# A four-layer graph network on one core: merged register loads, later sums in layer 3, layer 2's one-hot columns through ScalarE

## The chip, the core and the metric

One core of a Trainium2 chip runs the whole program. The metric is the device time of one execution in microseconds (us), as the median of several runs. TensorE is written PE (PEld is its weight load), VectorE DVE, ScalarE ACT, GpSimd POOL, SyncE SP.

## The reference, cut to what matters

Four residual graph layers follow each other over 6250 nodes with 256 features and 100000 edges sorted by destination. Layer 1 is a normalised sum over edges, layer 2 an attention with 8 heads whose scores are a dot product per edge, layer 3 a GAT block whose scores are a sum of three numbers per head. Layers 2 and 3 share one pattern:

```python
scores = jnp.einsum('ehd,ehd->eh', q[dst], k[src] + ep[:, None, :]) * scale      # layer 2
alpha = leaky_relu(a_src[src] + a_dst[dst] + a_edge)                            # layer 3
m = jax.ops.segment_max(scores, dst, num_segments=n)
ex = jnp.exp(scores - m[dst])
s = jax.ops.segment_sum(ex, dst, num_segments=n)
out = jax.ops.segment_sum(ex[:, :, None] * v[src], dst, num_segments=n) / s      # per head
```

## The kernel before

The edges are walked in 832 steps (NS) of up to 128 edges that share one tile of 128 destination nodes. A step gathers its 128 source rows from DRAM with one indirect DMA, which GpSimd issues (L669 in layer 1, L1068 in layers 2 and 3), and sums them into the destination tile with one fp32 matmul, whose weights are a one-hot matrix (`sel`: edge by destination) and whose moving operand is the row times its exponential (`wgt`). Sums are kept in four PSUM banks (BANKS). After each step ACT copies the bank of the step before to `acc` (L1369, in layer 1 L799) and clears the next bank with a copy of zeros (L1334, L784). Which bank and which place that is stands in tables made at the start (`k.steps`, in `walk_tables`), and the engines read it into registers with register loads, through `offsets` (L629, the load itself is L631): four values a load, ACT with three loads for every four steps.

`attention_edges` (L955) holds layers 2 ("e2", `scored` true) and 3 ("e3"). Each engine's program is written by hand in ticks, one step a tick, 32 ticks a loop iteration (`ticks`, `body(it, u)`), and in each tick an engine does the parts whose lag falls there; semaphores tie the engines together. Sixteen steps are a group, and once a group the running maximum is carried on by a chain through DVE, PE and ACT (ticks 6 to 16 of the next group): scans (L1130 to L1177), five small matmuls (L1313 to L1329), ACT's `drop` (L1353) and at last the exponentials `ex` (L1358). At tick 32 + 2 + n DVE builds one-hot columns for four steps (L1221) and `wgt` (L1224), the latter frees four of the 32 slots of `got`, and GpSimd may gather four more. In layer 2 the key of a slot is read by L1237 (a sum with the edge part), multiplied with the query (L1250) that PE fetches with the one-hot rows `tr` (L1302), and reduced (L1255). The rows of `tr` come from DRAM as bf16 (`selt`), and ACT widens them (L1348). In layer 3 PE fetches `a_dst` from three bf16 parts, three matmuls a step (L1307).

The sum of a step follows its `wgt` by LATE = 6 ticks less two. Ahead of a group's first sum DVE multiplies the open bank with a factor `fac` (L1213), for which it waits for the sum of the step before and for ACT's clear. In layer 3 PE issues FILL = 2 matmuls on zeros (L1279) ahead of each sum (L1281). The rings `sel` and `wgt` hold 16 steps. In layer 2 they lie in the room of `x`, which is saved to DRAM before and loaded again after; in layer 3 in a tile of their own (`le_room`). Loads between stages go through `load` (L1395), which waits for all of its DMAs.

## Time and profile before

| | us |
|---|---|
| runs, median of 3 | 5547.19 (5544.95 to 5550.36) |
| the profiled execution | 5557.91 |
| its span in the trace | 5556.1 |

The trace is of the profiled execution, 10.7 us above the median. By stage, from the windows of the trace: layer 1's edges 1077 us, layer 2's 1579 us (and 42 us until the last sums are in), layer 3's 1225 us (and 46 us). Together they are 71% of the span; the rest is set-up, layer 0, projections and the feed-forward part. A row of waits names who waited, for whom, for how long in total, how often, and the longest. "issue" is time in which an engine waited for nothing that the profile shows: its queue was busy with instructions such as register loads.

### The profile page before, as it was taken

The numbers are of one execution on the slowest core, as the hardware profiler recorded it, in microseconds if no ns is written. First come the engines' busy times: TensorE is split into PE (matmuls) and PEld (weight loads), VectorE is DVE, ScalarE is ACT, GpSimd is POOL, SyncE is SP. The second block draws the span as 40 slices with busy tenths as digits, with TensorE's granted clock in tenths as the row PEclk, the third lists the DMA queues.
The fourth block names the chain that finished last, engine by engine and source line by source line (L and its number), as shares of the span: only waits on it lengthen the run. The fifth ranks groups of instructions, "written<-read, shape, count | busy, mean of one in ns | idle before, by whom it ended". The sixth has DMA issues, their size and how long they took to land. (4 is left out here: it accounts for less than half of the span.)

```text
span 5556.1 us, 101114 instructions
## 1 busy us (share of the span) xinstructions
PE 3654.7 (66%) x18328; PEld 2616.0 (47%) x18329; DVE 3300.9 (59%) x7103; ACT 2283.5 (41%) x6607; POOL 2913.2 (52%) x2871
## 2 busy tenths in 40 slices
PE   1033677777773877666666667489977777777770
PEld 0022455554552744444444444279964555555540
DVE  6434455555556588888888788362225555555559
ACT  2123445545542134444444444433334444444443
POOL 2143677777760265555555555140017666666646
PEclk9976899999886878888888898699988988888895
DMA  4321556566552465565555556200024444444431
GB/s 128 86 70 59 146 167 170 166 168 169 166 162 77 128 178 163 171 168 163 169 168 168 160 167 169 84 1 0 0 78 127 119 118 117 117 119 120 118 80 46
DMA packets 488061, 687.82 MB, mean 124 GB/s; under 512 B 196723, under 2 KB 361937, under 8 KB 487597
## 3 DMA queue, kind: packets, MB, share of 16 engines
q0 software_dynamic: 154832, 464.50, 30.5%
q1 hardware_dynamic: 333020, 221.40, 13.4%
q14 instruction: 183, 1.49, 0.1%
q8 instruction: 26, 0.43, 0.0%
HBM read 591.76 MB, written 95.43 MB: 124 GB/s over the span
## 5 line engine op out<-in xcount | busy, mean ns | idle before, releaser
L1068 POOL DMA_INDIRECT e_got<-t_kv,srct x832 | 905.6, 1088 | 674.5 <-DVE xr L1224 480.4
L1068 POOL DMA_INDIRECT e_got<-t_xp,srct x832 | 857.2, 1030 | 368.0 <-issue 239.3
L1369 ACT ACTIVATE acc<-e_sum x1664 | 646.5, 389 | 981.6 <-PE e_sum L1281 681.4
L669 POOL DMA_INDIRECT l_got<-t,srct x832 | 823.7, 990 | 253.6 <-PE l_sum L750 133.8
L750 PE MATMUL l_sum<-l_got,l_sel 128*128 128x256 f32 x1664 | 627.7, 467 | 290.6 <-DMA l_got<-t,srct 258.6
L1281 PE MATMUL e_sum<-xr 128*128 128x264 f32 x1664 | 597.4, 467 | 151.1 <-ACT e_sum L1334 110.6
L1334 ACT ACTIVATE e_sum<-e_zeros 128x264 f32 (+1 forms) x1672 | 653.6, 391 | 24.6 <-POOL e_zeros L1064 21.8
L1281 PE MATMUL e_sum<-le_room 128*128 128x264 f32 x1664 | 589.3, 440 | 0.0
L1302 PE MATMUL e_pq<-acc,xr 128*128 x1664 | 534.7, 453 | 72.9 <-DVE xr L1250 62.4
L799 ACT ACTIVATE acc<-l_sum x832 | 318.1, 382 | 539.1 <-PE l_sum L750 508.7
L1279 PE MATMUL e_sum<-e_idle 128*128 128x248 bf16 x1664 | 353.6, 299 | 244.4 <-ACT e_sum L1334 121.4
L750 PEld LDWEIGHTS l_sum<-l_got,l_sel 128*128 128x128 f32 x1664 | 284.0, 213 | 452.0 <-issue 447.9
L1281 PEld LDWEIGHTS e_sum<-xr 128*128 128x128 f32 x1664 | 319.1, 216 | 297.3 <-issue 255.1
L1302 PEld LDWEIGHTS e_pq<-acc,xr 128*128 128x128 f32 x1664 | 361.8, 229 | 204.5 <-issue 141.9
L719 DVE CAST l_turned<-l_pr 128x512 bf16<-128x512 f32 x208 | 143.8, 691 | 333.3 <-PE l_pr L768 308.5
L1063 POOL MEMSET e_idle<- 128x512 bf16 x2 | 1.0, 524 | 637.3 <-POOLq L1758 430.5
L784 ACT ACTIVATE l_sum<-l_zeros 128x256 f32 (+1 forms) x836 | 320.0, 383 | 11.5 <-POOL l_zeros L665 11.4
L1250 DVE TENSOR_TENSOR xr<-xr,e_pq 128x512 f32<-128x512 f32 x416 | 278.7, 676 | 66.8 <-PE e_pq L1302 56.6
L1237 DVE TENSOR_TENSOR xr<-e_got,xr 128x1024 f32<-128x1024 f32 x208 | 253.5, 1219 | 105.0 <-DMA e_got<-t_kv,srct 104.9
L1281 PEld LDWEIGHTS e_sum<-le_room 128*128 128x128 f32 x1664 | 292.7, 220 | 17.3 <-issue 0.3
L1279 PEld LDWEIGHTS e_sum<-e_idle 128*128 128x128 bf16 x1664 | 120.9, 103 | 365.1 <-issue 314.5
L596 PE MATMUL p_pj_t<-ident,p_pj_z 128*128 128x128 f32 x392 | 82.5, 296 | 305.4 <-ACT p_pj_z L569 303.6
(288 smaller groups left out, 6726.2 us busy)
## 6 DMA issues: line engine op xcount, KB each, us to landing
e_selt<-one_hot_rows SPq DMA_DIRECT2D x416, 128.0 KB, 2.9
l_ef<-in_edge_attr_dram SPq DMA_DIRECT2D x832, 32.0 KB
one_hot_rows<-l_turned SPq DMA_DIRECT2D x208, 128.0 KB
l_got<-t,srct POOLq DMA_INDIRECT x832
layer_edge_part<-l_ep SPq DMA_DIRECT2D x52, 256.0 KB
xr<-layer_edge_part SPq DMA_DIRECT2D x52, 256.0 KB, 3.8
e_got<-t_kv,srct POOLq DMA_INDIRECT x832
e_got<-t_xp,srct POOLq DMA_INDIRECT x832
```

The source lines that it names most:

```text
L669: pool.indirect_dma_start(got[:, t % R, :], None, table, bass.IndirectOffsetOnAxis(k.src[:, t:t + 1], 0)).then_inc(s_got[t % R], 16)
L750: nc.tensor.matmul(banks[:, ds(at[0][u % 4], D)], sel[:, u % 8, :], got[:, u % R, :], start=False, stop=True, skip_group_check=True).then_ ...
L784: clear = lambda at: nc.scalar.activation(banks[:, at], zeros[:, :], ACT.Copy).then_inc(s_clear, 1)
L799: nc.scalar.activation(k.acc[:, ds(at[1][u % 4], D)], banks[:, ds(at[0][u % 4], D)], ACT.Copy).then_inc(s_acc, 1)
L1068: pool.indirect_dma_start(got[:, t % U, :], None, table, bass.IndirectOffsetOnAxis(k.src[:, t:t + 1], 0)).then_inc(s_got[t % U // 4], 16)
L1237: nc.vector.tensor_tensor(prod[:, slot % 8:slot % 8 + 4, :].rearrange("p s (h c) -> p s h c", h=H), got[:, slot:slot + 4, 0:D].rearrange(" ...
L1250: nc.vector.tensor_tensor(two, two, pq[:, m * 512:m * 512 + 2 * D], ALU.mult).then_inc(s_mul, 1)
L1279: nc.tensor.matmul(banks[:, ds(own_bank[0][a % 4] + AW, 512 - AW)], idle[:, 0:P], idle[:, 0:512 - AW], start=False, stop=True, skip_group_ ...
L1281: nc.tensor.matmul(banks[:, ds(own_bank[0][a % 4], AW)], sel[:, a % 16, :], wgt[:, a % 16, :], start=False, stop=True, skip_group_check=Tr ...
L1302: last = nc.tensor.matmul(pq[:, 2 * n * D // 2:2 * n * D // 2 + D], one_hot, k.acc[:, ds(tile + AW, D)], start=True, stop=True)
L1334: clear = lambda at: nc.scalar.activation(banks[:, at], zeros[:, :], ACT.Copy).then_inc(s_clear, 1)
L1369: nc.scalar.activation(k.acc[:, ds(at[1][r % 4], AW)], banks[:, ds(at[0][r % 4], AW)], ACT.Copy).then_inc(s_acc, 1)
```

## The change

Four things are done at once.

1. **Tables and register loads.** `steps` is an int16 table now. The bank to evict, the place in `acc` and the bank to clear stand side by side, and ACT loads 24 values with one load for 8 steps (`evictions`). PE loads 16 values at a time, its destination tiles too. In layers 2 and 3 both load once more at the head of a loop iteration, because the lag falls inside a run of 8 or 16.
2. **Layer 3.** LATE is 24 and the rings hold 32 steps; `fac` has two buffers, and PE's matmul for the factor waits for the factor of the group before, no longer for DVE's scaling. The matmuls on zeros are gone. The three parts of `a_dst` lie side by side, so one matmul of 24 columns fetches them, and DVE adds them with a reduction (new step "parts"). The rings lie in the room of `x` there too, so `x` is saved ahead of the projection and loaded again behind the edges.
3. **Layer 2.** LATE is 8. DVE no longer builds the one-hot columns of layer 2: layer 1 builds them in bf16 anyway and now also stores them (`selb_dram`, 208 writes of 128 KB), SP loads them (208 reads of 128 KB), and ACT widens them to f32 (`s_sel`, 33 ticks behind the step). PE waits for `s_sel` besides `s_wgt`. In layer 1 DVE waits for the store of the buffer that it overwrites.
4. ACT's loop body in layer 2 shrinks from 250 rows of its program to 216; the one of layer 3 had 232. PE's in layer 3 shrinks from 422 to 209.

```diff
-OWN, CLEAR, LAST, SLOT = 0, 32, 64, 96
+EVICT, OWN, SLOT, PART = 0, 32, 64, 96
+IN_ACT, IN_PE = 8, 16
...
-ROOM = 16 * (P + AW)
-FILL = 2
...
-                v(nc.vector.tensor_scalar(own, all_j[OWN:OWN + 1, :], 0.0, None, ALU.add))
-                v(nc.vector.tensor_scalar(clear, all_j[CLEAR:CLEAR + 1, :], 2.0, None, ALU.add))
-                v(nc.vector.tensor_scalar(last, all_j[LAST:LAST + 1, :], 3.0, None, ALU.add))
-                v(nc.vector.tensor_scalar(slot, all_j[SLOT:SLOT + 1, :], float(AW), None, ALU.mult))
-                for row in (own, clear, last):
-                    v(bank(row))
...
+                evict = k.steps[EVICT:EVICT + 1, :].rearrange("p (s r) -> p r s", r=3)
...
+                v(nc.vector.tensor_scalar(own_j[:, 0, :], j_of(EVICT), 3.0, None, ALU.add))
+                v(nc.vector.tensor_scalar(own_j[:, 1, :], j_of(EVICT), 2.0, None, ALU.add))
+                v(nc.vector.tensor_scalar(own_j[:, :, :], own_j[:, :, :], BANKS - 1, 9, ALU.bitwise_and,
+                                          ALU.logical_shift_left))
+                v(nc.vector.tensor_copy(evict[:, 0, :], own_j[:, 0, :]))
+                v(nc.vector.tensor_scalar(evict[:, 1, :], j_of(EVICT), float(AW), None, ALU.mult))
+                v(nc.vector.tensor_copy(evict[:, 2, :], own_j[:, 1, :]))
+                v(nc.vector.tensor_scalar(slot, j_of(SLOT), float(AW), None, ALU.mult))
+                v(nc.vector.tensor_scalar(part, j_of(PART), float(3 * H), None, ALU.mult))
...
+def evictions(nc, k, s):
+
+    v = offsets(nc, k.steps[EVICT:EVICT + 1, ds(s * 3, 3 * IN_ACT)], mybir.EngineType.Activation, (NT - 1) * AW)
+    return [a if n % 3 == 1 else nc.s_assert_within(
+        a, 0, (BANKS - 1) * 512, skip_runtime_bounds_check_because="a bank's number, two bits") for n, a in enumerate(v)]
...
+                        sp.dma_start(k.selb_dram.ap()[:, ds(f * (4 * P), 4 * P)],
+                                     selb[:, n, :, :].rearrange("p s c -> p (s c)")).then_inc(s_put[n], 16)
...
+                        wait(dve, s_put[u // 4 % 2], (it * (U // 8) + u // 8) * 32)
...
+                        if u % IN_PE == 0:
+                            at[0] = offsets(nc, k.steps[OWN:OWN + 1, ds(t, IN_PE)], mybir.EngineType.PE, (BANKS - 1) * 512)
...
-    U, LAG, LATE = 2 * G, 40, 6
...
+    LATE, RING = (8, 16) if scored else (24, 32)
+    LAG = -(-(U + LATE + 1) // 4) * 4
...
+                    if scored and (q := quad(it, u, U - 8)):
+                        f, slot, t = q
+                        n = slot // 4 % 4
+                        wait(sp, s_sel, f - 3)
+                        sp.dma_start(selb[:, n, :], k.selb_dram.ap()[:, ds(f * (4 * P), 4 * P)]).then_inc(s_selb[n], 16)
...
-                            nc.vector.tensor_tensor(per_step(lg[:, par, :]), last_cols(par),
-                                                    per_step(pq[:, par * 512:par * 512 + FW]), ALU.add).then_inc(s_stat, 1)
+                            nc.vector.tensor_reduce(
+                                per_step(lg[:, par, :]),
+                                pq[:, par * 512:par * 512 + 3 * FW].rearrange("p (s m h) -> p s h m", m=3, h=H), AX.X,
+                                ALU.add).then_inc(s_stat, 1)
+                            own(b, "parts")
+                            nc.vector.tensor_tensor(per_step(lg[:, par, :]), per_step(lg[:, par, :]), last_cols(par),
+                                                    ALU.add).then_inc(s_stat, 1)
...
-                    if g := group(it, u, LATE, 2):
+                        nc.vector.tensor_scalar(fac[:, par, :], px[:, 192:192 + H], 1.0, None, ALU.add).then_inc(s_stat, 1)
...
-                        wait(dve, s_mm, t - 12)
+                        wait(dve, s_mm, t + 4 - RING)
+                        if not scored:
+                            nc.vector.tensor_tensor(
+                                sel[:, slot % RING:slot % RING + 4, :], k.iota[:, :].unsqueeze(1).to_broadcast([P, 4, P]),
+                                k.drel[:, ds(t, 4)].unsqueeze(2).to_broadcast([P, 4, P]), ALU.is_equal)
                         nc.vector.tensor_tensor(
-                            sel[:, slot % 16:slot % 16 + 4, :], k.iota[:, :].unsqueeze(1).to_broadcast([P, 4, P]),
-                            k.drel[:, ds(t, 4)].unsqueeze(2).to_broadcast([P, 4, P]), ALU.is_equal)
...
+                        if a % 4 == 0 and scored:
+                            pe.wait_ge(s_sel, it * QB + a // 4 + 1)
...
-                        for n in range(FILL if not scored else 0):
-                            nc.tensor.matmul(banks[:, ds(own_bank[0][a % 4] + AW, 512 - AW)], idle[:, 0:P],
-                                             idle[:, 0:512 - AW], start=False, stop=True, skip_group_check=True)
-                        nc.tensor.matmul(banks[:, ds(own_bank[0][a % 4], AW)], sel[:, a % 16, :], wgt[:, a % 16, :],
+                        nc.tensor.matmul(banks[:, ds(own_bank[0][a % IN_PE], AW)], sel[:, a % RING, :], wgt[:, a % RING, :],
...
-                            if m == 0 or u == 0:
-                                own_tile[0] = offsets(nc, k.steps[SLOT:SLOT + 1, ds(t, 4)] if scored else
-                                                      k.step_j[:, ds(t, 4)], mybir.EngineType.PE,
-                                                      (NT - 1) * AW if scored else NT - 1)
+                            if m == 0 and (slot % IN_PE == 0 or u < 4):
+                                own_tile[0] = offsets(nc, k.steps[(SLOT if scored else PART):(SLOT if scored else PART) + 1,
+                                                                  ds(t - slot % IN_PE, IN_PE)], mybir.EngineType.PE,
+                                                      (NT - 1) * AW if scored else (NT - 1) * 3 * H)
...
-                                    o = slot // G * 512 + (slot % G + n) * H
-                                    for part_ in range(3):
-                                        last = nc.tensor.matmul(pq[:, o:o + H], one_hot,
-                                                                a_dst[:, ds(tile * H + part_ * (NT * H), H)],
-                                                                start=(part_ == 0), stop=(part_ == 2))
+                                    o = slot // G * 512 + (slot % G + n) * 3 * H
+                                    last = nc.tensor.matmul(pq[:, o:o + 3 * H], one_hot, a_dst[:, ds(tile, 3 * H)],
+                                                            start=True, stop=True)
...
-                        wait(pe, s_scaled, g[0])
+                        wait(pe, s_stat, stat(g[0] - 1, "fac"))
...
+                    if scored and (q := quad(it, u, U + 1)):
+
+                        f, slot, t = q
+                        n = slot // 4 % 4
+                        act.wait_ge(s_selb[n], 16 * (it * 2 + (u - U - 1) // G + 1))
+                        wait(act, s_mm, t + 4 - RING)
+                        nc.scalar.activation(sel[:, slot % RING:slot % RING + 4, :].rearrange("p s c -> p (s c)"),
+                                             selb[:, n, :], ACT.Copy).then_inc(s_sel, 1)
...
-                        if r % 4 == 0 or u == 0:
-                            for n, row in enumerate((LAST, SLOT, CLEAR)):
-                                at[n] = offsets(nc, k.steps[row:row + 1, ds(s - r % 4, 4)], mybir.EngineType.Activation,
-                                                (NT - 1) * AW if row == SLOT else (BANKS - 1) * 512)
+                        if r % IN_ACT == 0 or u == 0:
+                            at[0] = evictions(nc, k, s - r % IN_ACT)
...
+                with nc.Block() as block:
+                    @block.sync
+                    def _(sp):
+                        sp.dma_start(k.x_dram.ap(), xrv).then_inc(s_keep3, 16)
...
                                                (w3d, None, H, None, [], lambda t: a_dst[:, ds(t * H, H)])])
-                split3(nc, a_dst[:, :], a_parts[:, :], NT * H)
-            with nc.sbuf_tensor("le_room", [P, ROOM], F32) as room:
-                attention_edges(nc, "e3", k, t_xp, 0, a_parts, room[:, :])
+                split3(nc, a_dst[:, :], a_parts[:, :])
+            with nc.Block() as block:
+                @block.sync
+                def _(sp):
+                    sp.wait_ge(s_keep3, 16)
...
-            load(nc, "ld5", [(b3[:, :], spread(bias3)), (g3[:, :], spread(gamma3)), (be3[:, :], spread(beta3))])
+            load(nc, "ld5", [(xrv, k.x_dram.ap()), (b3[:, :], spread(bias3)), (g3[:, :], spread(gamma3)), (be3[:, :], spread(beta3))])
```

Three places in the order of instructions. On ACT in layer 2, behind a widening of `selt` (L1348 before, L1380 after), three loads of four values stand before:

```order
L1346 ISA
L69 ISA
L1348 ACTIVATE xr<-e_selt 128x512
L631 ISA
L631 TENSOR_LOAD steps
L631 ISA
L631 TENSOR_LOAD steps
L631 ISA
L631 TENSOR_LOAD steps
L69 REGISTER_ALU
L1369 ISA
L1369 ACTIVATE acc<-e_sum 128x264
```

and now (L1400 evicts, L1358 clears, L1372 is the new widening of one-hot columns):

```order
L69 REGISTER_ALU
L1400 ISA
L1400 ACTIVATE acc<-e_sum 128x264
L1401 REGISTER_ALU
L1358 ISA
L1358 ACTIVATE e_sum<-xr 128x264
L1400 ISA
L1400 ACTIVATE acc<-e_sum 128x264
L1401 REGISTER_ALU
L1358 ISA
L1358 ACTIVATE e_sum<-xr 128x264
L1372 ACTIVATE xr<-e_selb 128x512
```

The loads have left this place, and one widening for four steps has come in.

On PE in layer 3, at a step whose fetch of `a_dst` follows, before and after:

```order
L631 ISA
L631 TENSOR_LOAD steps
L1274 REGISTER_ALU
L1275 REGISTER_ALU
L1279 ISA
L1279 MATMUL e_sum<-e_idle 128x248 x2
L1281 ISA
L1281 MATMUL e_sum<-le_room 128x264
L1307 ISA
L1307 MATMUL e_pq<-a_parts,e_selt 128x8
L1307 ISA
L1307 MATMUL e_pq<-a_parts,e_selt 128x8
```

```order
L1304 REGISTER_ALU
L1307 ISA
L1307 MATMUL e_sum<-xr 128x264
L1332 ISA
L1332 MATMUL e_pq<-a_parts,e_selt 128x24
L1332 ISA
L1332 MATMUL e_pq<-a_parts,e_selt 128x24
L1304 REGISTER_ALU
```

The matmuls on zeros and two of three fetching matmuls a step are gone, and the load has moved to one place in sixteen steps (and the head of an iteration).

On DVE in layer 2, between two products with the query, before and after:

```order
L1219 REGISTER_ALU
L69 ISA
L1221 ISA
L1221 TENSOR_TENSOR xr<-iota,drel 128x512
L1224 TENSOR_TENSOR xr<-e_got,e_ex 128x1056
L1255 TENSOR_REDUCE e_lg<-xr 128x32
L1080 ISA
L1237 TENSOR_TENSOR xr<-e_got,xr 128x1024
```

```order
L1245 REGISTER_ALU
L69 ISA
L1251 TENSOR_TENSOR xr<-e_got,xr 128x1056
L1282 TENSOR_REDUCE xr<-xr 128x32
L1101 ISA
L1264 TENSOR_TENSOR xr<-e_got,xr 128x1024
```

The build of one-hot columns (L1221) has left; `wgt` (L1251 now) follows directly.

## Rows read from the trace of the kernel before

**Rows 1.** Stages: span, busy PE PEld DVE ACT POOL, PE clock, DMA share, GB/s.

```profile
578.70:1655.90 1077.20, 799.56 (x3726) 557.46 (x3727) 556.18 (x1242) 539.00 (x1662) 823.65 (x832) 0.90 0.60 167
1909.00:3488.00 1579.00, 1082.28 (x3654) 718.57 (x3654) 1309.21 (x2248) 662.34 (x1905) 904.65 (x832) 0.85 0.60 169
...
4145.10:5370.20 1225.10, 911.52 (x6075) 621.01 (x6076) 640.24 (x1574) 547.00 (x1699) 857.22 (x832) 0.87 0.44 120
```

**Rows 2.** Who GpSimd waited for, layer 2, then layer 3 (us, times, longest).

```profile
POOL e_got L1068 <- DVE xr L1224: 480.4, 196, 5.8
...
POOL e_got L1068 <- issue: 239.3, 786, 0.3
POOL e_got L1068 <- DVE le_room L1224: 128.8, 46, 5.0
```

**Rows 3.** Who DVE and ACT waited for in layer 2.

```profile
DVE xr L1237 <- DMA e_got<-t_kv,srct: 102.4, 80, 9.4
...
DVE xr L1221 <- ACT e_ex L1358: 55.6, 23, 3.1
...
ACT e_drop L1353 <- DVE e_rise L1185: 300.5, 51, 8.3
...
ACT e_ex L1358 <- issue: 95.0, 23, 4.9
```

**Rows 4.** Order of time in layer 2: start, us, engine, operation, [idle before].

```profile
2610.45 1.25 DVE L1224 TENSOR_TENSOR xr<-e_got,e_ex 128x1056 f32<-128x1056 f32 x1
...
2611.97 0.94 POOL L1068 DMA_INDIRECT e_got<-t_kv,srct  x1 [2.26 <-DVE xr L1224]
...
2621.64 1.23 DVE L1237 TENSOR_TENSOR xr<-e_got,xr 128x1024 f32<-128x1024 f32 x1 [1.67 <-DMA e_got<-t_kv,srct]
...
2626.81 0.69 DVE L1221 TENSOR_TENSOR xr<-iota,drel 128x512 f32<-128x512 f32 x1 [2.36 <-ACT e_ex L1358]
```

**Rows 5.** The page's groups: busy us, mean ns | idle before.

```profile
L1281 PE MATMUL e_sum<-le_room 128*128 128x264 f32 x1664 | 589.3, 440 | 0.0
...
L1221 DVE TENSOR_TENSOR xr<-iota,drel 128x512 f32<-128x512 f32 x208 | 141.2, 679 | 56.0 <-ACT e_ex L1358 56.0
L1348 ACT ACTIVATE xr<-e_selt 128x512 f32<-128x512 bf16 x208 | 129.6, 623 | 29.3 <-PE e_pq L1302 26.3 <-DMA e_selt<-one_hot_rows 2.9
```

**Rows 6.** Register loads of ACT (4 values) and DVE (1): min/median/max ns.

```profile
L631 ACTq TENSOR_LOAD <-steps x2022: 309/479/917, 579.7 to 5406.3; - x184
...
L631 DVEq TENSOR_LOAD <-steps x104: 302/308/549, 1959.1 to 5389.5; - x104
```

**Rows 7.** Who DVE and ACT waited for in layer 3.

```profile
DVE e_sum L1213 <- PE e_sum L1281: 171.9, 21, 8.3
DVE e_sum L1213 <- ACT e_sum L1334: 136.3, 28, 7.8
...
ACT e_drop L1353 <- DVE e_rise L1185: 152.2, 50, 3.3
...
ACT e_ex L1358 <- DVE e_lg L1196: 0.5, 1, 0.5
```

**Rows 8.** TensorE in layer 3, in order of time.

```profile
4706.76 1.09 PE L1281 MATMUL e_sum<-le_room 128*128 128x264 f32 x2
4707.65 0.62 PE L1279 MATMUL e_sum<-e_idle 128*128 128x248 bf16 x2
...
4711.00 0.61 PE L1281 MATMUL e_sum<-le_room 128*128 128x264 f32 x2
```

**Rows 9.** Loading x back, and the loads behind layer 3, in order of time.

```profile
3530.06 0.33 SPq L1401 DMA_DIRECT2D xr<-rows_kept  x1
3549.37 0.39 SPq L1401 DMA_DIRECT2D wot<-in_L_gnn_Wo_dram  x1
...
5410.34 0.34 SPq L1401 DMA_DIRECT2D bias3t<-in_L_gnn_bias_dram  x1
...
5415.87 0.52 DVE L1775 TENSOR_SCALAR rd<-acc 128x392 f32<-128x392 f32 x1 [14.94 <-PEq L1397]
```

More of the change, by code:

```diff
@@ L55 @@
 I32 = mybir.dt.int32
+I16 = mybir.dt.int16
 ALU = mybir.AluOpType
@@ L364, in _ @@
                 dve.wait_ge(s_ijback, 48)
-                bank = lambda row: nc.vector.tensor_scalar(row, row, BANKS - 1, 9, ALU.bitwise_and, ALU.logical_shift_left)
-                own, clear, last, slot = (k.steps[n:n + 1, :] for n in (OWN, CLEAR, LAST, SLOT))
-                v(nc.vector.tensor_scalar(own, all_j[OWN:OWN + 1, :], 0.0, None, ALU.add))
-                v(nc.vector.tensor_scalar(clear, all_j[CLEAR:CLEAR + 1, :], 2.0, None, ALU.add))
-                v(nc.vector.tensor_scalar(last, all_j[LAST:LAST + 1, :], 3.0, None, ALU.add))
-                v(nc.vector.tensor_scalar(slot, all_j[SLOT:SLOT + 1, :], float(AW), None, ALU.mult))
-                for row in (own, clear, last):
-                    v(bank(row))
+                evict = k.steps[EVICT:EVICT + 1, :].rearrange("p (s r) -> p r s", r=3)
+                own, slot, part = (k.steps[n:n + 1, 0:NS] for n in (OWN, SLOT, PART))
+                j_of = lambda n: all_j[n:n + 1, :]
+                v(nc.vector.tensor_scalar(own_j[:, 0, :], j_of(EVICT), 3.0, None, ALU.add))
[7 more added lines that the diff above has]
+                v(nc.vector.tensor_scalar(part, j_of(PART), float(3 * H), None, ALU.mult))
+                v(nc.vector.tensor_scalar(j_of(OWN), j_of(OWN), BANKS - 1, 9, ALU.bitwise_and, ALU.logical_shift_left))
+                v(nc.vector.tensor_copy(own, j_of(OWN)))
                 for c0 in range(0, NT + NC, NC):
@@ L445, in globals_of @@
     k.src = sb("srct", [P, NS], I32)
-    k.steps = sb("steps", [P, NS], I32)
+    k.steps = sb("steps", [P, 3 * NS], I16)
     walk = sb("walk", [P, NS], I32)
@@ L788, in _ @@
                 act.wait_ge(s_clear, BANKS)
[L789 removed]
+                at = [None]
                 def body(it, u):
                     s = it * U + u
[L793 to L796 removed]
+                    if u % IN_ACT == 0:
+                        at[0] = evictions(nc, k, s)
+                    last, slot, clean = at[0][3 * (u % IN_ACT):3 * (u % IN_ACT) + 3]
                     wait(act, s_mm, s)
                     wait(act, s_acc, s)
[L799 to L800 removed]
+                    nc.scalar.activation(k.acc[:, ds(slot, D)], banks[:, ds(last, D)], ACT.Copy).then_inc(s_acc, 1)
                     act.wait_ge(s_clear, s + BANKS)
[L802 removed]
+                    clear(ds(clean, D))
                 ticks(act, NS, U, 0, body)
@@ L1005, in attention_edges @@
         s_selt = [sem(f"sselt{n}") for n in range(4)]
+        s_selb, s_sel = [sem(f"sselb{n}") for n in range(4)] if scored else None, sem("ssel")
         s_key, s_mul, s_dot = sem("skey"), sem("smul"), sem("sdot")
@@ L1056, in body @@
                         sp.dma_start(flags[:, par, 0:RW], k.runs.ap()[ds(b * FW, FW), :]).then_inc(s_ld[par], 16)
-                ticks(sp, NS, U, 2, body, 2)
+                ticks(sp, NS, U, U, body, 2)
                 for n in range(2):
@@ L1200, in maxima @@
                         dve.wait_ge(s_pe, move(b, "factor"))
-                        nc.vector.tensor_scalar(fac[:, :], px[:, 192:192 + H], 1.0, None, ALU.add).then_inc(s_stat, 1)
+                        nc.vector.tensor_scalar(fac[:, par, :], px[:, 192:192 + H], 1.0, None, ALU.add).then_inc(s_stat, 1)
                 def body(it, u):
-                    if g := group(it, u, LATE, 2):
+                    if g := group(it, u, LATE % G, 2 + LATE // G):
                         b, par, pair = g
@@ L1753, in _, with split3 @@
                     sp.wait_ge(s_out[n], 16 * len(range(n, NT, U)))
-def split3(nc, a, parts, n):
+def split3(nc, a, parts):
     with nc.semaphore("split3") as s_v, nc.Block() as block:
@@ L1761, in _ @@
             v = Chain(dve, s_v)
+            a3 = a.rearrange("p (t h) -> p t h", h=H)
             for m in range(3):
-                part = parts[:, m * n:(m + 1) * n]
-                v(nc.vector.tensor_copy(part, a))
-                v(nc.vector.tensor_tensor(a, a, part, ALU.subtract))
+                part = parts.rearrange("p (t m h) -> p t m h", m=3, h=H)[:, :, m, :]
+                v(nc.vector.tensor_copy(part, a3))
+                v(nc.vector.tensor_tensor(a3, a3, part, ALU.subtract))
 def denominators(nc, tag, k, rd):
```

66 lines of the change are left out of this document (29 added, 37 removed).

## The prediction

> **What bounds the kernel now.** I read the windows by stage first, then who waited for whom in each stage, then a few rows in order of time. A group is 16 steps, so each edge stage has 52 of them. Layer 1 takes 1077.2 us, 20.7 a group [rows 1]. GpSimd is busy 823.65 us there, and between two gathers lies a pause of 0.304 us even when it waits for nothing (239.3 us over 786 pauses in layer 3 [rows 2]): 823.65 + 832 x 0.304 = 1076.6 us, the whole stage. Layer 1 is bound by the issue of gathers, and lighter register loads can't shorten it. The same floor is 904.65 + 253 = 1158 us (22.3 a group) in layer 2 and 857.22 + 253 = 1110 us (21.35 a group) in layer 3, against stages of 1579.0 (30.4 a group) and 1225.1 (23.6). So these two have something to give: 421 and 115 us at the most.
>
> In layer 2 DVE is busy 1309.21 of 1579.0 us, 25.2 a group, and GpSimd waits 480.4 us for DVE's `wgt` [rows 1, 2]. What DVE itself waits for is the gathers' landing, 102.4 us, and ACT's exponentials, 55.6 us in 23 waits [rows 3]. In order of time this is a circle [rows 4]: `wgt` ends at 2611.7, four gathers follow, DVE reads what they brought at 2621.64, 9.9 us later, having waited 1.67; from there to the end of the next `wgt` but one (2626.81 + 0.69 + 1.25 = 2628.7) are 7.1 us, of which 2.36 are the wait for ACT. Without that wait the circle is 9.9 + 4.7 = 14.6 us for eight steps, 29.3 a group; with 55.6/52 = 1.1 us for the exponentials it is 30.4, the stage's own period.
>
> In layer 3 DVE is busy only 12.3 us a group (640.24/52). It waits 171.9 us for PE and 136.3 us for ACT at the scaling of a bank, 5.9 us a group [rows 7]: DVE hurries ahead and then stands until PE has caught up, and GpSimd with it (128.8 us [rows 2]). PE is busy 17.5 us a group. It is the slow partner.
>
> **Register loads.** ACT loads in 0.309 to 0.479 us what is four values, DVE loads one value in 0.302 to 0.308 [rows 6]. Three more values cost about nothing, so I take 0.5 us for a load of 24 as for one of 16. The other end is a load that grows with its values: 6 x 0.479 = 2.9 us, and from the longest one 6 x 0.917 = 5.5 us. Nearest is the pair of rows that differ in values alone. ACT's loads in an iteration of 32 steps fall from 27 to 5 in layers 2 and 3: 13.5 x 0.479 = 6.5 us a group become 1.3. PE's fall to a third. In layer 1 this is free time beside the gathers: 0.
>
> The Trainium skill speaks against the merging: Runtime: NRT & Kernel Launch, section Instruction fetch mechanics, says that a register load takes some 200 ns for each register even in bulk. By it a load of four would be 0.8 us, and this trace has 0.309 to 0.479, so here the measured rows decide. For 24 values the rule gives 4.8 us; what the kernel would then take stands below, beside the rival.
>
> **Layer 2.** The build of one-hot columns leaves DVE: 141.2 us, 2.7 a group [rows 5]. In the circle of rows 4 it stands once in eight steps, so the circle falls by 0.68, to 13.9, 27.9 a group. ACT's late exponentials are the second part: 95.0 us of "issue" ahead of them in 23 pauses of 4.1 us, once for each loop iteration [rows 3], and layer 3, whose loop body is 232 rows of the program instead of 250, has no such pause (0.5 us for DVE is its only wait there [rows 7]). The new body has 216 rows. I count the 1.1 us as gone. Period 27.9 instead of 30.4: 2.5 x 52 = **-130 us**. ACT pays 0.62 us for each widening [rows 5], 2.5 a group; with 12.7 us busy, 5.8 of waiting for `rise` (300.5/52) and 1.3 for loads that is 22.3 us, under 27.9. SP's new loads are issued 9 ticks before ACT wants them; behind their wait for `s_sel` stand SP's next one-hot rows, which have 7 ticks to spare, so they cost nothing. Best case: all of DVE's 2.7 and the 1.1 show, 26.6 us, -198. Worst: the bytes behind each four gathers grow by 128 KB on some 1.1 MB, 12%, and the landing eats that much more, about 1 us a circle, 29.9 us: -25. I take the circle, since its sum meets the period.
>
> **Layer 3.** LATE = 24 takes the weights off PE's way, and the matmuls on zeros and two thirds of the fetches go. A sum takes 0.89 us from start to start at the low clock (4706.76 to 4707.65, with one of the fills behind), and by 0.61 to 1.09 about 0.50 at the high one [rows 8]: 8.0 or 14.2 us a group. The rest of PE's work is at most 17.5 - 589.3/52 = 6.2 us now [rows 1, 5], fills and fetches included. With a granted clock of 0.85 to 0.9, as layers 1 and 2 have without fills [rows 1], that is about 16 us, with loads and the chain's waits (1.5 and 3) 20.6. That is under GpSimd's floor of 21.35, so GpSimd becomes the bound. I take 21.6: 2.0 x 52 = **-102 us**. Best 21.35, -115; worst 23, -30, if PE stays ahead of the floor. The extra reduction on DVE ("parts", under 0.6 us a group by its neighbours) is covered by DVE's 5.9 us of waiting.
>
> **What is paid for it.** x is loaded back behind layer 3, with nothing beside it: layer 2's load of the same size takes 19.3 us up to the next block, the loads there now 5.5 [rows 9]; with both about 21, **+15**. The saving of x goes before the projection; it keeps the queues busy for as long, and the projection's first stores stand behind it while its ring of four buffers fills: **+4** (0 to 8). Behind the last weight of layer 3 stand 18 more sums than before, at 0.5 to 0.9 us: **+10** (9 to 16); in layer 2 two: **+2**. Three more table operations and a double one at the start, and the split in strides: **+3**. Layer 1 stores 208 x 128 KB more and DVE waits for that store five ticks (6.4 us) after it may be issued: 0, up to +50 if it does not land in time. Sum +34.
>
> **The sum.** -130 - 102 + 34 = -198 us. Against the profiled execution's 5557.9 that is 5360; against the median of 5547.2, 10.7 us lower, it is **5349**.
>
> **The rivals.**
> *Landing holds layer 2.* The circle's 9.9 us are mostly gathers and DMA, and DVE's saved time only turns into longer waits for them. For it: GpSimd is already released by each `wgt`, and the DMA share is 0.60. Period 29.9, 105 us less gain: 5454.
> *PE or the chain holds layer 3.* Without fills the clock could drop, and at 0.6 PE's group is 14.2 + 6.2 + 4.5 = 25 us less what goes; against it the 0.85 of layer 2, whose PE is no busier. Period 23, 72 us less gain: 5421.
> *Layer 1 grows.* The wait for the store turns up, 1 us a group: 5401.
> *Both stages hold:* 5349 + 105 + 72 = 5526, 0.4% under before, and without any gain at all 5581.
> *Slower: the load of 24 values takes 5.5 us,* the value that grows from ACT's longest load. Its place is ACT, in order with evictions, clears and the chain. With 2.5 loads a group ACT needs 12.7 + 2.5 + 5.8 + 13.8 = 34.8 us in layer 2, 10.5 + 2.9 + 13.8 = 27.2 in layer 3 and 10.4 + 11 = 21.4 in layer 1: 4.4 + 3.6 + 0.7 = 8.7 us over before, 452 us, and with 34 on top 6033. It decides from 3.8 us a load, where 21.0 + 2.5X and 13.4 + 2.5X add up to today's 54.0 less 0.65 for what is paid. Against it stand the rows of one and four values. By the 4.8 us of the skill's rule, named above, it would be about 5810.
>
> **How the numbers follow.** The forecast 0.60 (5290 to 5410), landing 0.14, PE 0.12, layer 1 0.05, both holding 0.03, the slow load 0.06. The range from 5285 to 5460 takes in the first four and leaves out some 0.17. A measurement of this kernel can tell about 0.2% from no change. Faster by more: 0.60 + 0.14 + 0.12 + 0.05 + half of 0.03, 0.92; same 0.01; slower 0.07.
>
> **What would show it.** In the changed profile: ACT's register loads near 0.5 us at the median; layer 2's gathers over about 1450 us, no "issue" ahead of the exponentials, and DVE's wait for the gathers as the largest one left; layer 3's gathers over about 1123 us with GpSimd hardly waiting for `wgt`, and no wait of DVE at the scaling; PE's clock there 0.8 to 0.9; 20 us between layer 3's last eviction and the division; layer 1 still at 1077. The forecast is wrong if ACT's loads exceed 2 us, if layer 2's period stays near 30, or if layer 3's gathers still wait for `wgt`.

## The result and the profile after

The changed kernel takes **6445.3 us** (median of 4 runs, 6442.7 to 6456.5), the kernel before, run beside it, 5546.1. The ratio is 1.162, 95% interval 1.160 to 1.164: 16% slower, where 3.6% faster was forecast.

The stages first, in the columns of [rows 1]:

```profile
572.40:1861.00 1288.60, 803.48 (x3714) 633.27 (x3714) 554.26 (x1240) 525.47 (x1652) 826.86 (x832) 0.80 0.57 160
2119.90:3914.00 1794.10, 1127.63 (x3648) 768.47 (x3648) 1186.12 (x2048) 742.09 (x2097) 892.94 (x832) 0.82 0.56 163
4596.80:6201.60 1604.80, 943.02 (x2788) 579.56 (x2788) 670.97 (x1626) 525.54 (x1656) 853.42 (x832) 0.56 0.33 91
```

Each stage is longer: layer 1 by 211 us, layer 2 by 215, layer 3 by 380, together 806. Another 26 us lie between layer 2's last gather and layer 3's first (683 against 657), and 57 behind layer 3's last gather (243 against 186). No engine got busier by anything like that: DVE is down by 123 us in layer 2, as it was meant to be, and GpSimd's busy time is what it was in layers 1 and 3. So engines wait more. The register loads, which don't count as busy, are what the forecast rested on (engine, count, ns min/median/max); beside [rows 6]:

```profile
L638 PEldq TENSOR_LOAD <-steps x362: 3788/3962/4655, 571.8 to 6261.6; - x181
L638 ACTq TENSOR_LOAD <-steps x362: 5013/5056/6852, 573.4 to 6273.2; - x181
...
L638 DVEq TENSOR_LOAD <-steps x104: 282/287/518, 2172.8 to 6241.2; - x104
```

A load of 24 values takes 5.06 us on ACT, one of 16 takes 3.96 us on PE, against 0.5 in the forecast. "ACT's loads exceed 2 us" was the first of the signs by which the prediction was to be called wrong. The Trainium skill's some 200 ns a register (Runtime: NRT & Kernel Launch, section Instruction fetch mechanics), over which the prediction let the rows of one and four values decide, is met here: 5056/24 = 211 ns.

Who waited for whom, over the windows of layer 2 and then of layer 3 (us in total, times, longest):

```profile
POOL e_got L1089 <- DVE xr L1251: 693.7, 151, 9.2
...
ACT acc L1400 <- issue: 429.2, 94, 5.2
...
DVE xr L1277 <- PE e_pq L1328: 199.8, 72, 6.0
PE e_sum L1307 <- issue: 175.5, 49, 4.5
PE e_pq L1328 <- issue: 165.4, 59, 8.4
...
POOL e_got L1089 <- DVE xr L1251: 527.6, 97, 10.6
...
ACT acc L1400 <- issue: 375.2, 77, 5.2
...
DVE e_sum L1239 <- PE e_sum L1307: 258.5, 44, 6.2
DVE e_lg L1122 <- PE e_pq L1332: 256.9, 48, 8.7
```

"Issue" is where a register load shows: the engine waits for nothing that the profile records. ACT stands 429 us so in layer 2 ahead of its evictions and PE 341 ahead of sums and fetches. In the kernel before it was 137 and 37 (35.4 ahead of the sums, 1.2 ahead of the fetches):

```profile
ACT acc L1369 <- issue: 136.8, 135, 1.6
...
PE e_sum L1281 <- issue: 35.4, 59, 0.8
```

What that does to the others is seen in order of time (start, us, engine, line, operation, idle before and its releaser), layer 2:

```profile
2999.67 0.39 ACT L1400 ACTIVATE acc<-e_sum  x1 [5.12 <-issue]
3000.16 1.29 DVE L1264 TENSOR_TENSOR xr<-e_got,xr 128x1024 f32<-128x1024 f32 x1 [2.47 <-DMA e_got<-t_kv,srct]
3000.27 0.62 ACT L1372 ACTIVATE xr<-e_selb 128x512 f32<-128x512 bf16 x1
...
3004.85 2.07 PE L1328 MATMUL e_pq<-acc,xr 128*128 x4 [3.14 <-issue]
3005.36 0.39 ACT L1400 ACTIVATE acc<-e_sum  x1 [4.47 <-issue]
3006.96 0.69 DVE L1277 TENSOR_TENSOR xr<-xr,e_pq 128x512 f32<-128x512 f32 x1 [5.52 <-PE e_pq L1328]
...
3011.45 0.94 POOL L1089 DMA_INDIRECT e_got<-t_kv,srct  x1 [9.07 <-DVE xr L1251]
```

The register loads of this stretch (same columns as above, then the start):

```profile
L638 ACTq TENSOR_LOAD <-steps x1: 5033/5033/5033, 3000.1 to 3000.1; - x1
L638 PEldq TENSOR_LOAD <-steps x1: 3977/3977/3977, 3000.6 to 3000.6; - x1
```

PE loads 16 tile offsets from 3000.6 on, for 3.98 us, ahead of the fetches at 3004.85, so its fetches come late; DVE has stood 5.52 us for them, and GpSimd's next four gathers wait 9.07 us for the weighted rows (`wgt`) that DVE makes behind. [Rows 4] had 9.9 us from `wgt` to the next product, with 1.67 us of waiting.

### The profile page after: what moved, and what is told of

Same layout as the page of the kernel before. It is cut to its first block and busy times, and to the rows that moved or that the text cites. A ratio compares the mean times of both kernels' runs of the same rounds, so it can differ in the third digit from the quotient of the medians.

```text
span 6445.0 us, 89047 instructions
## 1 busy us (share of the span) xinstructions
PE 3766.1 (58%) x15000; PEld 2722.9 (42%) x15001; DVE 3206.4 (50%) x6950; ACT 2353.0 (37%) x6815; POOL 2900.0 (45%) x2869
## 5 line engine op out<-in xcount | busy, mean ns | idle before, releaser
L1307 PE MATMUL e_sum<-xr 128*128 128x264 f32 x3328 | 1511.6, 580 | 825.7 <-ACT e_sum L1358 373.8
L1089 POOL DMA_INDIRECT e_got<-t_kv,srct x832 | 893.3, 1074 | 901.5 <-DVE xr L1251 693.7
L1307 PEld LDWEIGHTS e_sum<-xr 128*128 128x128 f32 x3328 | 796.3, 271 | 1131.8 <-issue 1006.0
L1400 ACT ACTIVATE acc<-e_sum x1664 | 646.8, 389 | 1715.2 <-PE e_sum L1307 863.1
L768 PE MATMUL l_sum<-l_got,l_sel 128*128 128x256 f32 x1664 | 656.3, 507 | 499.5 <-ACT l_sum L802 307.4
L768 PEld LDWEIGHTS l_sum<-l_got,l_sel 128*128 128x128 f32 x1664 | 351.9, 248 | 569.9 <-issue 547.6
L1358 ACT ACTIVATE e_sum<-xr 128x264 f32 (+1 forms) x836 | 328.4, 393 | 14.9 <-POOL xr L1085 14.8
L1358 ACT ACTIVATE e_sum<-e_zeros 128x264 f32 (+1 forms) x836 | 327.4, 392 | 7.1 <-POOL e_zeros L1085 7.0
L1332 PEld LDWEIGHTS e_pq<-a_parts,e_selt 128*128 128x128 bf16 x832 | 112.6, 136 | 394.5 <-issue 359.1
L1239 DVE TENSOR_TENSOR e_sum<-e_sum,e_fac 128x264 f32 x104 | 45.9, 442 | 460.8 <-PE e_sum L1307 431.0
L1251 DVE TENSOR_TENSOR xr<-e_got,e_ex 128x1056 f32<-128x1056 f32 x208 | 260.4, 1252 | 0.0
L1251 DVE TENSOR_TENSOR xr<-e_got,xr 128x1056 f32<-128x1056 f32 x208 | 258.6, 1244 | 0.0
```

The lines of the kernel that those rows point to most:

```text
L768: nc.tensor.matmul(banks[:, ds(at[0][u % IN_PE], D)], sel[:, u % 8, :], got[:, u % R, :], start=False, stop=True, skip_group_check=True).t ...
L1089: pool.indirect_dma_start(got[:, t % U, :], None, table, bass.IndirectOffsetOnAxis(k.src[:, t:t + 1], 0)).then_inc(s_got[t % U // 4], 16)
L1251: nc.vector.tensor_tensor(wgt[:, slot % RING:slot % RING + 4, :].rearrange("p s (h c) -> p s h c", h=H), got[:, slot:slot + 4, first:].rea ...
L1307: nc.tensor.matmul(banks[:, ds(own_bank[0][a % IN_PE], AW)], sel[:, a % RING, :], wgt[:, a % RING, :], start=False, stop=True, skip_group_ ...
L1358: clear = lambda at: nc.scalar.activation(banks[:, at], zeros[:, :], ACT.Copy).then_inc(s_clear, 1)
L1400: nc.scalar.activation(k.acc[:, ds(slot, AW)], banks[:, ds(last, AW)], ACT.Copy).then_inc(s_acc, 1)
```

## The experiments

Theory A: the large register loads are the whole loss, by their number of values. It and its rivals were set up before the runs: B, the int16 type is what makes them slow; C, what goes on beside them; D, loads and, in layer 3, the clock; E, the loads cost little and the new order or ScalarE's new work is the loss. F (the low clock of layer 3 costs time of its own in the changed kernel) and G, H, I (where the gain comes from) came in with later runs; the expectations state them.

The stage columns below run from the first gather's start to the last one's end, each from one trace of that kernel, so a few us between two kernels say little. "Against before" is the ratio of medians with its 95% interval. The kernel before was measured again beside each set of kernels, on several chips, so kernels of different sets are compared by the ratio.

| kernel | layer 1 | layer 2 | layer 3 | us | against before |
|---|---|---|---|---|---|
| before | 1077 | 1579 | 1225 | 5546 | 1 |
| changed | 1289 | 1794 | 1605 | 6445 | 1.162 (1.160 to 1.164) |
| e3: before + merged int16 loads | 1317 | 2036 | 1855 | 6934 | 1.251 (1.248 to 1.253) |
| e2: changed, small loads | 1088 | 1464 | 1169 | 5427 | 0.979 (0.976 to 0.982) |
| e4: e2 + matmuls on zeros | 1084 | 1474 | 1154 | 5418 | 0.977 (0.974 to 0.980) |
| e6: changed + matmuls on zeros | 1302 | 1800 | 1603 | 6478 | 1.167 (1.164 to 1.170) |
| e7: e2, DVE's columns | 1073 | 1476 | 1166 | 5438 | 0.980 (0.979 to 0.982) |
| e8: e2, short ring in layer 3 | 1087 | 1474 | 1150 | 5406 | 0.974 (0.972 to 0.975) |
| e9: changed, int32 tables | 1088 | 1433 | 1156 | 5374 | 0.968 (0.967 to 0.970) |
| e13: e9, ACT's table int16 | 1402 | 1658 | 1475 | 6299 | 1.135 (1.133 to 1.137) |
| e14: e9, PE's table int16 | 1100 | 1682 | 1423 | 5933 | 1.069 (1.067 to 1.071) |
| e10: before + LATE = 8 | 1076 | 1487 | 1153 | 5386 | 0.971 (0.969 to 0.972) |
| e16: before + two factors only | 1076 | 1569 | 1225 | 5550 | 1.000 (0.999 to 1.001) |
| e11: e9, short ring | 1091 | 1431 | 1151 | 5358 | 0.966 (0.965 to 0.968) |
| e12: e11, DVE's columns | 1074 | 1489 | 1152 | 5398 | 0.974 (0.972 to 0.975) |
| e15: e11, x stays in place | 1094 | 1431 | 1154 | 5347 | 0.963 (0.961 to 0.965) |

### Is it the loads? Small ones put back, and large ones alone

```diff
-IN_ACT, IN_PE = 8, 16
+IN_ACT, IN_PE = 4, 4
-    k.steps = sb("steps", [P, 3 * NS], I16)
+    k.steps = sb("steps", [P, 2 * NS], I32)
-    v = offsets(nc, k.steps[EVICT:EVICT + 1, ds(s * 3, 3 * IN_ACT)], ...)
+    rows = [offsets(nc, k.steps[row:row + 1, ds(s, 4)], ...) for row in (LAST, SLOT, CLEAR)]
```

> The changed kernel with the register loads of the kernel before: int32 tables, four values a load, three loads on ACT; the other parts of the change stay. Theory A (the large loads are the whole loss): layer 1 is back at 1077 us, layer 2 at about 1450 to 1500, layer 3 at about 1130 to 1200, and the kernel at 5350 to 5450 us. Theory D (loads, and in layer 3 also TensorE's clock, which fell from 0.87 to 0.56 when the matmuls on zeros went): layer 1 and layer 2 as in A, but layer 3 stays at 1300 to 1400 us at a clock near 0.6, the kernel at 5480 to 5620. Theory E (the loads cost little, the new order or ScalarE's new work is the loss): 6200 us or more.

Measured 5427 us: 1018 of the loss are gone with the large loads alone. The reverse, the kernel before with nothing but the merged int16 loads (their rows, `evictions`, and the indices that follow):

> The kernel before with nothing but the merged loads: int16 tables, 24 values a load on ACT, 16 on PE. Theory A or D: each stage grows, layer 1 by 211 us as in the changed kernel, layers 2 and 3 by 200 to 350 each, so 6150 to 6450 us, at least as slow as the changed kernel in layer 2. Theory E: 5500 to 5600 us.

Measured 6934 us, 489 us **more** than the changed kernel, and above the 6150 to 6450 that were expected: layer 2 grew by 457 us and layer 3 by 630, not by 200 to 350. So the merged loads are more than the whole loss, and the rest of the change gives some of it back. Theory E is out.

### What makes a load slow? A table of sizes

A first try at the table (e1) gave the kernel before again (5556 us): nothing used the loaded values, and the trace has no such loads. In the second each value addresses a column that is read:

```diff
         run_flags(nc, k)
+        load_sizes(nc, k)
...
+                    for j in offsets_24_i16(nc, s16[0:1, :][:, ds(24 * r, 24)], mybir.EngineType.Activation):
+                        use["ACT"](c, j)
```

> The kernel before, with a block behind the run flags in which ACT, PE and DVE load 1, 2, 3, 4, 5, 6, 8, 12, 16 and 24 values, from a table of int32 and from one of int16, three times each, and read a column at each value, so that the loads are kept. Theory A (the cost goes by the number of values): 0.3 to 0.5 us up to four values, from there 0.2 to 0.25 us more for each, near 3.8 for 16 and 5.0 for 24, alike in both types. Theory B (int16 is what makes a load slow): int32 near 0.5 us at 24 values, int16 several us from few values on. Theory C (the loads of the changed kernel are slow through what goes on beside them): all near 0.5 us here.

ACT's rows (each size has a line of its own), int32 with 1, 3, 4, 8, 16 and 24 values, then int16 with 1, 4, 16 and 24:

```profile
L1795 ACTq TENSOR_LOAD <-walk x3: 298/298/476, 236.2 to 320.4; - x3
L1805 ACTq TENSOR_LOAD <-walk x3: 690/697/697, 237.5 to 321.6; - x3
L1810 ACTq TENSOR_LOAD <-walk x3: 304/312/312, 238.5 to 322.6; - x3
L1825 ACTq TENSOR_LOAD <-walk x3: 542/548/549, 241.7 to 326.6; - x3
L1835 ACTq TENSOR_LOAD <-walk x3: 1017/1018/1019, 245.1 to 330.0; - x3
L1840 ACTq TENSOR_LOAD <-walk x3: 1488/1493/1499, 248.0 to 332.6; - x3
L1845 ACTq TENSOR_LOAD <-steps x3: 272/276/276, 251.8 to 336.4; - x3
L1860 ACTq TENSOR_LOAD <-steps x3: 884/885/886, 253.9 to 338.8; - x3
L1885 ACTq TENSOR_LOAD <-steps x3: 3361/3375/3408, 265.3 to 349.9; - x3
L1890 ACTq TENSOR_LOAD <-steps x3: 5019/5022/5065, 270.3 to 354.9; - x3
```

Theories A and B are each half right. A value costs about 0.2 us ((5.022 - 0.276)/23 = 0.206), **except four int32 values in a piece, which cost 0.24 together** ((1.493 - 0.312)/5) and, alone, 0.31, less than half of three values (0.70). No size of int16 was fast. PE is alike: 1.617 us for 24 int32, 5.655 for 24 int16. Where the load begins counts too. ACT's load of five int32 values took 0.566 us from position 0, and 1.102 and 1.127 from 5 and 10:

```profile
L1815 ACTq TENSOR_LOAD <-walk x3: 566/1102/1127, 239.3 to 323.3; - x3
L1820 ACTq TENSOR_LOAD <-walk x3: 762/772/1316, 240.3 to 325.0; - x3
```

The second row is six values, 0.772 and 0.762 us from positions 0 and 12, 1.316 from 6. Positions 8 to 11 lie inside that slow load, so four values that begin at a multiple of four aren't enough: these rows fit a load cut into fours from its own start, with the start at a multiple of four. ACT's and PE's loads in the changed kernel all start so. Nothing but these loads ran here, and 24 int16 values took 5.02 us, close to the 5.06 in the changed kernel, so theory C is out.

### One thing changed: the type of the table

```diff
-    k.steps = sb("steps", [P, 3 * NS], I16)
-    walk = sb("walk", [P, NS], I32)
-    k.step_j, k.step_base = walk[0:1, :], walk[32:33, :]
+    k.steps = sb("steps", [P, 3 * NS], I32)
+    k.step_j, k.step_base = k.steps[PART:PART + 1, NS:2 * NS], k.steps[SLOT:SLOT + 1, NS:2 * NS]
```

Two rows that were int32 before move into the free half of the larger table, for room.

> The changed kernel with one thing different: the table of the merged loads is int32 instead of int16 (j's and the bases' rows lie in its free half so that it fits). The loads stay at 24 values on ACT and 16 on PE. By the table of sizes (1.49 us for 24 int32 values, 5.02 for 24 int16) ACT's load should fall from 5.06 to about 1.5 us and PE's from 3.96 to about 1.1, and with them the whole loss go: theory A (type and size of the load are the whole cause) says 5380 to 5430 us, no slower than the kernel with small loads, 5427. If it is the merging as such that hurts (one long stall in an engine's order where there were three short ones), ACT's load of 1.5 us in a piece would still show, and the kernel lie at 5450 to 5600.

Its loads, then its stages:

```profile
L637 PEldq TENSOR_LOAD <-steps x362: 1102/1277/1566, 570.4 to 5197.4; - x181
L637 ACTq TENSOR_LOAD <-steps x362: 1473/1497/1745, 572.0 to 5204.0; - x181
```

```profile
571.00:1659.10 1088.10, 791.31 (x3728) 560.18 (x3728) 559.94 (x1242) 543.42 (x1664) 834.85 (x832) 0.89 0.68 190
1913.90:3347.00 1433.10, 1049.30 (x3651) 754.05 (x3652) 1182.21 (x2048) 749.91 (x2100) 898.91 (x832) 0.85 0.70 204
4006.50:5162.70 1156.20, 794.53 (x2801) 496.26 (x2802) 671.89 (x1626) 532.20 (x1667) 903.03 (x832) 0.71 0.46 127
```

5374 us: the type alone is worth 1071 us, and the kernel with int32 tables is 3.2% faster than before. That lies inside the range that was given, but it is another kernel than the one that was forecast.

### ACT's loads or PE's?

The table is cut in two, `steps` for ACT and `firm` for PE and DVE, and only one of them is int16, here ACT's (e13); in e14 the two types are exchanged:

```diff
     k.steps = sb("steps", [P, 3 * NS], I16)
+    k.firm = sb("firm", [P, NS], I32)
...
-                        at = offsets(nc, k.steps[OWN:OWN + 1, ds(s, 1)], ...)
+                        at = offsets(nc, k.firm[OWN:OWN + 1, ds(s, 1)], ...)
```

> The changed kernel with int32 for PE's table (and DVE's) and int16 kept for ACT's: ACT's loads stay at 5.0 us, PE's fall from 3.96 to about 1.1 to 1.3. If ACT, with its chain of evictions and exponentials, is what carries the loss (the rival of the prediction, which priced ACT alone), at least 800 of the 1071 us between the changed kernel (6445) and the one with int32 (5374) stay: 6170 to 6445. If PE's loads carry most of it, 5500 to 5900. If both stand in one circle and their times add, the two kernels with one slow load each give losses that sum to about 1071.

> The reverse: int32 for ACT's table, int16 kept for PE's and DVE's, PE's loads at 3.96 us, ACT's at 1.5. If ACT carries the loss: 5374 to 5600 us. If PE carries it: 5900 or more. If their times add: 6445 + 5374 less what the other one gives.

ACT's loads of 5.06 us alone cost 925 us, PE's of 3.96 alone 559. So e13 lies where ACT was to carry the loss (6170 to 6445), and e14 where PE was (5900 or more): neither alone is the account. Over e9, layer 1 lost 314 us by ACT's and 12 by PE's, layer 2 lost 224 and 249, layer 3 lost 319 and 267. The two sum to 1484, not 1071: in layers 2 and 3 they stand partly beside each other (474 against 361 for both, 586 against 449), and neither is the sole cause. In layer 1 both together (200 us) cost less than ACT's alone. The traces show where: PE stands 494.2 us for ACT's clears there in e13, 302.5 in the changed kernel. Why is open.

### The clock without the matmuls on zeros

```diff
+                        for n in range(FILL if not scored else 0):
+                            nc.tensor.matmul(banks[:, ds(own_bank[0][a % IN_PE] + AW, 512 - AW)], idle[:, 0:P], ...)
                         nc.tensor.matmul(banks[:, ds(own_bank[0][a % IN_PE], AW)], sel[:, a % RING, :], ...)
```

> The changed kernel with the small loads and with the two matmuls on zeros ahead of each sum of layer 3 put back. Theory D (their lack costs the clock): layer 3's granted clock is back at 0.85 to 0.9 and the stage falls to 1130 to 1210 us, the kernel 100 us or more below the same kernel without them. Theory A (they only cost TensorE's time): no change or 10 to 60 us more than without them.

> The changed kernel, large loads and all, with the two matmuls on zeros ahead of each sum of layer 3 put back. Theory F (in the changed kernel the low clock of layer 3, 0.56, costs time of its own on top of the loads): the clock rises to 0.8 or more and the stage falls from 1605 to 1500 us or less, the kernel to 6340 or less. Theory A (the loads alone set the pace, the clock is idle time's companion): the stage stays within 20 us of 1605 or grows by the matmuls' own time, 6425 to 6500 us.

Layer 3 with these matmuls back, in the changed kernel (e6) and in the one with small loads (e4):

```profile
4619.50:6222.00 1602.50, 934.25 (x4340) 593.85 (x4340) 670.20 (x1626) 527.49 (x1657) 841.23 (x832) 0.74 0.34 92
```

```profile
4046.40:5200.60 1154.20, 787.06 (x4361) 518.98 (x4362) 671.98 (x1626) 523.75 (x1667) 900.89 (x832) 0.84 0.46 127
```

They lift the clock from 0.56 to 0.74 and the stage stays (1604.8 to 1602.5); the kernel as a whole is no faster (1.167 against 1.162). With small loads they lift it from 0.68 to 0.84, and the stage is 15 us shorter in one trace while the intervals of the ratios overlap. So theory F falls, and D with it: in layer 3 the low clock was not what cost the time.

### Where the gain comes from

```diff
-    U, LAG, LATE = 2 * G, 40, 6
+    U, LAG, LATE = 2 * G, 44, 8
-        fac = sb("fac", [P, H])
+        fac = sb("fac", [P, 2, H])
...
-                        wait(pe, s_scaled, g[0])
+                        wait(pe, s_stat, stat(g[0] - 1, "fac"))
```

> The kernel before with one part of the change: a group is summed eight ticks late instead of six in both layers (LATE = 8), the factors of two groups are kept, and PE's factor matmul waits for the last factor instead of the last scaling. Small loads, DVE's columns, matmuls on zeros and three fetches stay as they were. Theory G (this is what freed both layers): layer 2 at 1465 to 1490 us instead of 1579, layer 3 at 1150 to 1180 instead of 1225, 5380 to 5430 us. Theory H (layer 2's gain is from this, layer 3's from the missing matmuls on zeros and the merged fetches): layer 2 as in G, layer 3 at 1215 to 1235, 5440 to 5470. Theory I (neither): 5530 to 5560.

> The kernel before with the two factor tiles and PE's factor matmul waiting for the last factor, but LATE = 6 as before. If the two ticks more are what gives the 162 us of the kernel with both, 5530 to 5560 us here; if the second factor tile and the lighter wait do it, 5380 to 5420.

Theory G holds, with every number in its range: with two ticks more, 5386 us, 162 less than before and most of what the whole change can give. The second factor tile and the lighter wait alone give nothing. GpSimd's and DVE's waits of e10 in layer 3, against [rows 2, 7]:

```profile
POOL e_got L1068 <- issue: 253.4, 832, 0.3
```

```profile
DVE e_lg L1101 <- DMA e_got<-t_xp,srct: 256.5, 48, 22.5
...
DVE e_sum L1213 <- PE e_sum L1281: 13.4, 16, 0.9
```

Of the 171.9 us that DVE stood at the scaling for PE 13.4 are left, GpSimd waits for nobody but its own issue, and DVE now waits for the gathers. The ring of 32 was not needed:

> The kernel with the small loads, with LATE = 8 and rings of 16 in layer 3 instead of 24 and 32; everything else stays, the matmuls on zeros stay out. If the later sums are what frees GpSimd, layer 3 goes from 1169 us back to 1220 to 1260, with waits of GpSimd for the weights as in the kernel before (128.8 us): 5475 to 5520 us. If the missing matmuls on zeros and the merged fetches are what freed it, layer 3 stays within 15 us of 1169, or gets shorter by some microseconds through the shorter drain: 5410 to 5440 us.

Layer 3 took 1150 us with 16, 1169 with 32. The expectation put a stage that stays short down to the missing matmuls on zeros and the merged fetches; e10 keeps the matmuls on zeros and the three fetches and takes 1153 us all the same, so it is LATE = 8 that does it. The 19 us are in the gathers themselves: GpSimd is busy with them 915.9 us with 32 and 896.6 with 16. In layer 2 the columns were the second part:

> The kernel with the small loads, in which layer 2's one-hot columns are built by DVE again; their store in layer 1, their load and their widening on ACT are gone, everything else stays. If DVE's circle in layer 2 is what the step of the prediction took it for, layer 2 is 30 to 120 us longer than the 1464 us with ScalarE's columns (by the circle 0.68 us in eight steps, 71 us): 5470 to 5530 us. If the gain of layer 2 came from LATE = 8 and the shorter loop body alone, 5410 to 5440 us.

> As the kernel with int32 tables and merged loads, with LATE = 8 and rings of 16 in layer 3. Layer 3 is bound by GpSimd either way, so 5 to 20 us below the kernel with LATE = 24, by the shorter drain and 20 us by what the same step gave with small loads: 5370 to 5410 us.

> As the last one, with layer 2's one-hot columns built by DVE. With small loads the columns from ScalarE took 12 us off layer 2 and put 15 on layer 1. So here no difference of more than 15 us to the last one, 5365 to 5410 us. If instead ScalarE's columns pay once its loads are light, this one is 20 us or more slower.

With ACT's loads in threes of four, ScalarE's columns take 12 us off layer 2 and put 15 on layer 1. With the light int32 loads they take 58.6 us off it (1489.2 to 1430.6) for 17, and the whole is 40 us shorter: here the expectation of no difference was wrong, and e11's own 5370 to 5410 was missed by 12 us. Who waited at the exponentials of layer 2 shows a reason; e2's rows, then e9's:

```profile
ACT xr L1385 <- issue: 63.2, 21, 3.5
...
DVE xr L1246 <- ACT xr L1385: 32.2, 19, 2.2
```

```profile
ACT xr L1389 <- DVE xr L1221: 102.5, 50, 3.5
```

e2's exponentials come late behind ACT's own queue of work and loads, and DVE waits 32 us for them; e9's wait for DVE alone, and DVE never for them.

The rest of the change gave nothing. e12 has LATE = 8, the merged int32 loads, the merged fetches, no matmuls on zeros and DVE's columns: 5398 us, where e10, with LATE = 8 alone, took 5386 (some 14 us of e12 are the reload of x, see below). So the gain is LATE = 8 in both layers and, once ACT's loads are light, ScalarE's columns.

And e11 without saving x (layer 3's tiles in a room of their own, as before):

> The kernel with int32 tables and LATE = 8 with rings of 16 in layer 3 (5358 us), with layer 3's tiles in a room of their own as before, so that x needn't be saved and loaded again. The reload stood 15 us over before by the prediction, the save 4: 5335 to 5345 us. If saving x costs nothing, 5340 to 5350; if nothing of the two shows, 5358.

5347 us, ratio 0.963, the fastest of all, 3.7% under before. Behind the last gather stood 196.3 us, now 182.4.

## Why the prediction was wrong

**What bounds the kernel: held only where the loads are light.** In layer 3 of e9 and e10 GpSimd waits for nothing but its own issue, as forecast. Layer 2's period is 27.6 us in e9, where the circle said 27.9; its shares were others (below), so that it comes so near is luck. In the changed kernel itself it did not hold: there ACT and PE stood in their loads and held up the rest.

**Register loads: the step that failed.** "Three more values cost about nothing, so I take 0.5 us for a load of 24 as for one of 16": measured 5.06 and 3.96. Of the bounds 2.9 and 5.5 the upper was near. The pair of rows, one value 0.302 to 0.308 and four 0.309, was read as a line with no slope. The two are of different engines, and the 0.309 is the least of ACT's loads, whose median was 0.479. But the table of sizes bears the pair out (0.298 and 0.312 on ACT). It was the special pair: four int32 values in a piece cost what one does. The changed table was int16, for which no row of before stood, and the edit of the type was not priced at all. It alone is 1071 us of the 1096 between 5349 and 6445. The Trainium skill's 200 ns a register (Runtime: NRT & Kernel Launch, section Instruction fetch mechanics) is what a value takes in int16 or in an int32 load that begins off a multiple of four (0.21), and some three and a half times what each of four int32 values in a piece takes (0.06). The rows of before that overruled the rule were of that kind, and the changed loads were not.

**The slow rival was right in kind and short in size.** It had 6033 us at 5.5 us a load, on ACT alone. ACT alone gives 6299 (e13). By stage it had 36, 229 and 187 us over before; e13 has 325, 79 and 250. Layer 1 it all but missed, since it took ACT's work as a sum. In the rows in order of time above, the other engines wait while ACT or PE loads, and their work then follows rather than lies beside it; in layer 1 of e13 PE stands 494.2 us for ACT's clears and GpSimd 440.5 for PE. PE's 3.96 us it left out. The chances had a slip besides: the first four add up to 0.91, so the range left out 0.09, not 0.17.

**Layer 2: -130 forecast, -146 in e9, in other shares.** The columns give 58.6 us where the circle had 0.68 x 104 = 71. LATE = 8 gives 92.5 (e10). The "issue" ahead of ACT's exponentials (95.0 us in before) was put down to the loop's length; in e10, whose body holds the same instructions, the exponentials wait for DVE alone, and in e16, with LATE = 6, it is 94.4. So it was not the length of the body; it went with the place of the work in ACT's order, which LATE sets, and more isn't shown. In layer 2 the forecast didn't name LATE as a gain.

**Layer 3: -102 forecast, -69 in e9, -73 in e10.** GpSimd is the bound, as forecast; its floor was too low. With nothing to wait for, the same 832 gathers are busy 903 us (e9) instead of 857, and 903 + 253 = 1156 is the stage. The mis-sized term is the gathers' busy time, 857 us taken from a stage in which GpSimd also waited. What makes a gather longer isn't shown. The clock is 0.71 in e9, not the 0.85 to 0.9 assumed, and cost nothing seen.

**What is paid:** the reload forecast +15, measured 13.9; the save +4, measured about 0 (layer 2's end to layer 3's start 657.4 us with it in e11, 660.8 without in e15); the drain +10, measured 12.2 (208.5 us behind the last gather in e9, 196.3 in e11). **Layer 1** forecast at 0 (rival: 1 us a group): +11 in e9, a fifth of the rival. It isn't DVE's wait for the store (3.6 us in e9) but the gathers, busy 834.9 us beside it and 820.3 without (e12).

## What to carry to other kernels

A change of an operand's type is an edit of its own and wants a price, even where it only saves room. Two sizes that cost the same give no slope, and where a rule of the Trainium skill and a row disagree, look for the case in which both hold before one is dropped. Change the size and the type of a load in two runs, not in one. Where engines work in a circle, the stall of one is not hidden by its idle share, and two ticks more of distance may carry most of what a large rewrite gives.

## What was not expected of the hardware

- A register load costs about 0.2 us a value (ACT 0.206, PE (5.655 - 0.301)/23 = 0.233). In a load of int32 values that begins at a multiple of four, each four cost 0.24 us behind the first, so three int32 values (0.70 us) take longer than eight (0.55).
- 24 int16 values take 3.4 times as long as 24 int32 ones (5.02 against 1.49 us).
- In layer 3 the gathers get longer where GpSimd waits for nothing: 1.03 us on the mean in before, 1.09 in e9 (903.03/832), with the median at 0.946 in both. In layer 2 of before they took 1.09 (904.65/832) with 480.4 us of waiting, so the waiting alone doesn't set it.
